# u by one Silu between two table loads, units with C in four VectorE instructions, eleven of a batch's products with C on GpSimd, and a ring of three

## The edit

- u: the clamp, the three passes of the exponential form and GpSimd's product are replaced by one Silu of ScalarE at unit 6 of the batch before. Silu is in another table set than exp and ln, so a table load stands ahead of it and another ahead of the next exponential. The wait for the last use of u moves to ScalarE with it.
- Units whose product with C is VectorE's: the scan is cut into one over two of the three blocks (550 elements) and one over the third (275), and the product into one over two blocks (548) and one over the third (274). The first product waits for the first scan, the second for the second.
- GpSimd makes the products of units 1, 4, 7, 10, 13, 17, 19, 22, 24, 27 and 29 (11 of 32), VectorE 21.
- `hc` has three buffers in place of four. The index of a buffer counts on from one batch to the next by 21 or 11 units.

```diff
@@ -103,11 +102,12 @@
 
         UN = 2 * NS
         LP = L + 1
-        POOL_N = [n for n in range(NS - 2) if n % 3 == 1]
-        NP = len(POOL_N)
-        ND = NS - NP
-        RING = 4
+        POOL_U = [1, 4, 7, 10, 13, 17, 19, 22, 24, 27, 29]
+        NP = len(POOL_U)
+        ND = UN - NP
+        RING = 3
         RINGP = 2
+        JA = J - 1
         HALVES = [(0, 512), (512, J * L)]
         SLOTS = 8
         AHEAD = 4
...
@@ -227,6 +226,7 @@
         dbu_ok = sem("dbu_ok")
         da_ok = sem("da_ok")
         scan_ok = sem("scan_ok")
+        part_ok = sem("part_ok")
         hc_full = sem("hc_full")
         hc_free = sem("hc_free")
         hp_full = sem("hp_full")
...
@@ -290,7 +290,7 @@
         X_LAST, O_LAST, S_LAST, E_LAST = nth("x", 2), nth("o", 2), nth("s", 1), nth("e", 1)
         BC, Z_LAST, T_LAST = nth("bc", 0), nth("z", 2), nth("t", 1)
         AHEAD_OF = {"s": -2, "l": -2, "o": -1, "z": 0, "x": 1, "dt": 1, "bc": 1, "p": 1, "e": 2, "t": 2}
-        SG_AT, SILU_AT, GATE_AT, DELTA0_AT, DELTA1_AT = (6, 9, 10, 11), 13, 0, 24, 0
+        SILU_AT, GATE_AT, DELTA0_AT, DELTA1_AT = 6, 0, 24, 0
         SOFT_AT = {20: (0, 0), 21: (0, 1), 29: (1, 0), 30: (1, 1)}
         LN_AT = {4: (0, 1), 14: (1, 4), 15: (4, 6), 20: (6, 7), 23: (7, 10), 24: (10, 11), 26: (11, 13)}
         LN_OPS = 13
...
@@ -343,18 +343,18 @@
             return not isinstance(i, int) or active(i, kind)
 
         def on_pool(u):
-            return u % NS in POOL_N
+            return u in POOL_U
 
         def on_dve(u):
             return not on_pool(u)
 
         def dve_units(i, u):
 
-            return 2 * ND * i + sum(1 for v in range(u) if not on_pool(v))
+            return ND * i + sum(1 for v in range(u) if not on_pool(v))
 
         def pool_units(i, u):
 
-            return 2 * NP * i + sum(1 for v in range(u) if on_pool(v))
+            return NP * i + sum(1 for v in range(u) if on_pool(v))
 
         def unit_at(i, u):
 
...
@@ -527,14 +527,6 @@
                     gp.wait_ge(dbu_ok, UN * (i - 1) + NS * k + NS)
                 gp.tensor_tensor(du[:, k, :, :], delta[:, k, :, :], u_s[:, :, :], ALU.mult).then_inc(du_ok, 1)
 
-            def times_sigmoid(i):
-
-                gp.wait_ge(sg_ok, i + 1)
-                if not is_first(i):
-                    gp.wait_ge(skip_ok, i)
-                    gp.wait_ge(du_ok, 2 * i)
-                gp.tensor_tensor(u_s[:, :, :], relx[:, :, :], absx[:, :, :], ALU.mult).then_inc(u_ok, 1)
-
             def times_b(i, u):
 
                 k, n = u // NS, u % NS
...
@@ -554,31 +546,28 @@
                                  b_all[k][:, n:n + 2, :].unsqueeze(2).to_broadcast([128, 2, J, L]),
                                  du[:, k, :, :].unsqueeze(1).to_broadcast([128, 2, J, L]), ALU.mult).then_inc(dbu_ok, 2)
 
-            def times_c(i, u):
+            def times_c(i, u, p):
                 k, n = u // NS, u % NS
-                if n == POOL_N[0]:
+                if u == min(v for v in POOL_U if v // NS == k):
                     gp.wait_ge(c_in[k], 16 * i + 16)
                 gp.wait_ge(scan_ok, UN * i + u + 1)
                 m = pool_units(0, u)
                 if not (is_first(i) and m < RINGP):
                     gp.wait_ge(hp_free, pool_units(i, u) - RINGP + 1)
-                gp.tensor_tensor(hp[:, m % RINGP, :].rearrange("p (j t) -> p j t", j=J), dbu_s[:, u % SLOTS, :, 1:LP],
+                gp.tensor_tensor(hp[:, (m + NP * p) % RINGP, :].rearrange("p (j t) -> p j t", j=J), dbu_s[:, u % SLOTS, :, 1:LP],
                                  c_all[k][:, n:n + 1, :].to_broadcast([128, J, L]), ALU.mult).then_inc(hp_full, 1)
 
             def body(i, p, g):
                 for u in range(UN):
                     if u == DELTA1_AT:
                         delta_du(i, 1)
-                    if u == SILU_AT and not is_last(i):
-                        times_sigmoid(i + 1)
                     if u == DELTA0_AT and not is_last(i):
                         delta_du(i + 1, 0)
                     if u % 2 == 0 and is_unit(i, u + AHEAD):
                         times_b(*unit_at(i, u + AHEAD))
                     if u and on_pool(u - 1):
-                        times_c(i, u - 1)
-
-            times_sigmoid(0)
+                        times_c(i, u - 1, p)
+
             delta_du(0, 0)
             gp.wait_ge(pads, 2)
             for u in range(0, AHEAD, 2):
...
@@ -744,21 +733,13 @@
                     act.wait_ge(sp_exp, c + 4)
                     act.activation(absx[:, :, :], absx[:, :, :], ACT.Ln, bias=1.0).then_inc(sp_ln, 1)
 
-            def sigmoid(b, step, x_last):
-
-                c = 3 * b
-                if step == 0:
-                    act.wait_ge(misc_free, x_last + 1)
-                    act.activation(absx[:, :, :], relx[:, :, :], ACT.Relu, bias=c_sat[:, :]).then_inc(sg_exp, 1)
-                elif step == 1:
-                    act.wait_ge(sg_exp, c + 1)
-                    act.activation(absx[:, :, :], absx[:, :, :], ACT.Exp, scale=-1.0, bias=c_sat[:, :]).then_inc(sg_exp, 1)
-                elif step == 2:
-                    act.wait_ge(sg_exp, c + 2)
-                    act.activation(absx[:, :, :], absx[:, :, :], ACT.Ln, bias=1.0).then_inc(sg_exp, 1)
-                else:
-                    act.wait_ge(sg_exp, c + 3)
-                    act.activation(absx[:, :, :], absx[:, :, :], ACT.Exp, scale=-1.0).then_inc(sg_ok, 1)
+            def silu(b, x_last):
+
+                act.wait_ge(misc_free, x_last + 1)
+                if not is_first(b):
+                    act.wait_ge(skip_ok, b)
+                    act.wait_ge(du_ok, 2 * b)
+                act.activation(u_s[:, :, :], relx[:, :, :], ACT.Silu).then_inc(u_ok, 1)
 
             def exps(i, u):
 
...
@@ -783,8 +764,8 @@
                     for n, kind, j, k in uses_at(i, u - 1):
                         b = AHEAD_OF[kind]
                         take(number(i, n), bank(i, n, p), kind, j, k, i + b, (p + b) % 2)
-                    if u in SG_AT and has(i, "x"):
-                        sigmoid(i + 1, SG_AT.index(u), number(i, X_LAST))
+                    if u == SILU_AT and has(i, "x"):
+                        silu(i + 1, number(i, X_LAST))
                     if u in SOFT_AT and has(i, "x"):
                         soft(i + 1, *SOFT_AT[u])
                     if u in LN2_AT and has(i, "o"):
...
@@ -802,8 +783,7 @@
                     exps(0, 0)
                 take(c, c % 2, kind, j, k, b, b)
                 if kind == "x" and j == 2:
-                    for step in range(4):
-                        sigmoid(0, step, c)
+                    silu(0, c)
                 if kind == "p" and j == 2:
                     soft(0, k, 0)
                     soft(0, k, 1)
...
@@ -955,12 +935,12 @@
                 if on_pool(u):
                     pe.wait_ge(hp_full, pool_units(i, u) + 1)
                     for a, b in HALVES:
-                        mm = pe.matmul(y_ps[:, a:b], ident[:, :], hp[:, pool_units(0, u) % RINGP, a:b], start=False, stop=last)
+                        mm = pe.matmul(y_ps[:, a:b], ident[:, :], hp[:, (pool_units(0, u) + NP * p) % RINGP, a:b], start=False, stop=last)
                     mm.then_inc(hp_free, 1)
                 else:
                     pe.wait_ge(hc_full, dve_units(i, u) + 1)
                     for a, b in HALVES:
-                        mm = pe.matmul(y_ps[:, a:b], ident[:, :], hc[:, (dve_units(0, u) + 2 * ND * p) % RING, a:b],
+                        mm = pe.matmul(y_ps[:, a:b], ident[:, :], hc[:, (dve_units(0, u) + ND * p) % RING, a:b],
                                        start=False, stop=last)
                     mm.then_inc(hc_free, 1)
 
...
@@ -1108,12 +1087,17 @@
                 k = u // NS
                 dve.wait_ge(dbu_ok, UN * i + u + 1)
                 dve.wait_ge(da_ok, UN * i + u + 1)
-                a = da_ps[:, u % 2, 0:J * LP]
                 b = dbu_s[:, u % SLOTS, :, :].rearrange("p j t -> p (j t)")
-                o = b if on_pool(u) else a
-                if k == 1:
-                    a, b, o = a[:, ::-1], b[:, ::-1], o[:, ::-1]
-                dve.tensor_tensor_scan(o, a, b, 0.0, ALU.mult, ALU.add).then_inc(scan_ok, 1)
+                if on_pool(u):
+                    parts = [(0, J * LP, scan_ok)]
+                else:
+                    parts = [(0, LP * JA, part_ok), (LP * JA, J * LP, scan_ok)]
+                for lo, hi, signal in parts:
+                    x, y = da_ps[:, u % 2, lo:hi], b[:, lo:hi]
+                    o = y if on_pool(u) else x
+                    if k == 1:
+                        x, y, o = x[:, ::-1], y[:, ::-1], o[:, ::-1]
+                    dve.tensor_tensor_scan(o, x, y, 0.0, ALU.mult, ALU.add).then_inc(signal, 1)
 
             def times_c(i, u, p):
                 k, n = u // NS, u % NS
...
@@ -1122,9 +1106,12 @@
                 m = dve_units(0, u)
                 if not (is_first(i) and m < RING):
```

(14 more changed lines are left out.)

## The computation

```python
def step(h, inp):                      # selective scan, one direction
    d_t, u_t, b_t, c_t = inp
    dA = jnp.exp(d_t[..., None] * A)
    h = h * dA + (d_t * u_t)[..., None] * b_t[:, None, :]
    y_t = jnp.einsum('bdn,bn->bd', h, c_t)
    return (h, y_t)
...
xc = conv(x_conv) + conv_b
u = silu(xc)
delta = softplus(einsum('blr,dr->bld', dt_in, dtw_k) + dtb_k)
y_gated = (y_dirs[0] + flip(y_dirs[1])) * z
h = h + y_gated @ out_proj_w.T
```

## Baseline

| | |
|---|---|
| time of the profiled execution | 3148.23 us |
| its span | 3146.5 us |
| TensorE / VectorE / ScalarE / GpSimd busy over the span | 91% / 87% / 74% / 87% |
| stretch 1500 to 2000 us: TensorE / VectorE / ScalarE / GpSimd busy | 467.8 / 484.0 / 398.4 / 484.4 us |
| the same stretch: double-width products with B on GpSimd (16 a batch) | 97 |
| the same stretch: idle of GpSimd before products with B, before products with C | 6.6 / 7.6 us |
| mean granted clock of TensorE over the span | 0.977 |
| GpSimd product with B, with C, for u (mean of one) | 3389 / 1782 / 1936 ns |

### Its profile

The page is one execution under the profiler, slowest core; times in us unless marked ns, Lnnn a source line. Parts: engine busy times, 40 slices in busy tenths (PEclk is TensorE's granted clock), DMA queues, the critical chain, the costliest instruction groups (busy, mean ns, idle before and its releaser), DMA issues. The chain is left out here.

```text
span 3146.5 us, 45987 instructions
## 1 busy us (share of the span) xinstructions
PE 2872.2 (91%) x12380; PEld 1883.9 (60%) x12380; DVE 2738.5 (87%) x2083; ACT 2343.6 (74%) x5870; POOL 2726.7 (87%) x1172
## 2 busy tenths in 40 slices
PE   6899999999999999999999999999999987579998
PEld 4555555555555555555555555555555554369998
DVE  3999999999999999999999999999999999843332
ACT  5778887877777787777877888787777776465554
POOL 4999999999999999999999999999999999324443
PEclk8999999999999999999999999999999999879999
DMA  5333333333333333333333333333333333412221
GB/s 187 126 112 126 136 135 122 119 134 135 122 113 118 129 135 124 135 135 135 132 126 119 126 135 135 122 119 134 135 123 113 111 116 124 131 42 66 66 68 51
DMA packets 72419, 375.45 MB, mean 119 GB/s; under 512 B 17738, under 2 KB 42884, under 8 KB 55492
## 3 DMA queue, kind: packets, MB, share of 16 engines
q1 hardware_dynamic: 63748, 351.30, 31.9%
q0 software_dynamic: 8512, 22.46, 2.5%
HBM read 343.01 MB, written 30.71 MB: 119 GB/s over the span
## 5 line engine op out<-in xcount | busy, mean ns | idle before, releaser
L553 POOL TENSOR_TENSOR dbu_s<-rows_bc,du 128x1644 f32<-128x1644 f32 x512 | 1729.6, 3389 | 35.0 <-POOL hp L565 22.6
L775 ACT ACTIVATE da_ps<-delta,a_neg 128x274 f32<-128x274 f32 x3072 | 1343.4, 479 | 444.6 <-DVE hc L1127 366.7
L1116 DVE TENSOR_TENSOR_SCAN da_ps<-da_ps,dbu_s 128x825 f32<-128x825 f32 x704 | 1313.5, 1866 | 36.2 <-POOL dbu_s L553 36.1
L963 PE MATMUL y_ps<-hc,ident 128*128 128x512 f32 (+1 forms) x2816 | 1138.1, 528 | 111.8 <-DVE hc L1127 111.2
L963 PEld LDWEIGHTS y_ps<-hc,ident 128*128 128x128 f32 x2816 | 511.8, 192 | 595.1 <-issue 380.4
L1127 DVE TENSOR_TENSOR hc<-da_ps,rows_bc 128x822 f32<-128x822 f32 x704 | 713.6, 1014 | 75.0 <-DVE da_ps L1116 2.8
L565 POOL TENSOR_TENSOR hp<-dbu_s,rows_bc 128x822 f32<-128x822 f32 x320 | 569.9, 1781 | 49.3 <-DVE dbu_s L1116 49.0
L1116 DVE TENSOR_TENSOR_SCAN dbu_s<-da_ps,dbu_s 128x825 f32<-128x825 f32 x320 | 596.8, 1865 | 0.0
L958 PE MATMUL y_ps<-hp,ident 128*128 128x512 f32 (+1 forms) x1280 | 494.6, 508 | 3.7 <-POOL hp L565 3.6
L958 PEld LDWEIGHTS y_ps<-hp,ident 128*128 128x128 f32 x1280 | 242.3, 190 | 205.6 <-issue 154.2
L904 PE MATMUL misc<-hx,inT 96*128 96x274 f32 x1152 | 287.1, 400 | 3.2 <-ACT hx L652 1.7
(11 more groups left out here) (152 smaller groups left out, 2968.6 us busy)
## 6 DMA issues: line engine op xcount, KB each, us to landing
rows_bc<-bc_rows SPq DMA_DIRECT2D x128, 2192.0 KB, 8.9
xt<-in_patches SPq DMA_DIRECT2D x32, 591.0 KB, 3.8
h<-h_s SPq DMA_DIRECT2D x32, 222.8 KB
xh<-h SPq DMA_DIRECT2D x32, 222.8 KB
rows<-xh SPq DMA_DIRECT2D x32, 148.5 KB
rows<-xh SPq DMA_DIRECT2D x32, 147.0 KB
rows_bc<-in_w_head SPq DMA_DIRECT2D x1, 4096.0 KB, 12.3
rows<-xh SPq DMA_DIRECT2D x32, 115.5 KB
```

Of the source, the lines that this page charges most:

```text
L553: gp.tensor_tensor(dbu_s[:, s:s + 2, :, 1:LP], b_all[k][:, n:n + 2, :].unsqueeze(2).to_broadcast([128, 2, J, L]), du[:, k, :, :].unsqueeze ...
L775: e = act.activation(da_ps[:, u % 2, LP * j + 1:LP * j + LP], delta[:, k, j, :], ACT.Exp, scale=a_neg[:, J * k + j, n:n + 1])
L963: mm = pe.matmul(y_ps[:, a:b], ident[:, :], hc[:, (dve_units(0, u) + 2 * ND * p) % RING, a:b], start=False, stop=last)
L1116: dve.tensor_tensor_scan(o, a, b, 0.0, ALU.mult, ALU.add).then_inc(scan_ok, 1)
```

## Timing with the edit

New time over old: 1.0627, so slower.

The changed kernel takes 3348.09 us (median of 4 runs, 3342.52 to 3348.89) against 3149.19 us before: the ratio is 1.0627 with a 95% interval of 1.0609 to 1.0645. It is 199 us slower, about 6.2 us in each of the 32 batches.

The account below looks back on a forecast made before the run. VectorE was taken to bound the batch loop: 54 us saved less some 50 us of waits gave 4 us, plus 3 us in the prologue; with the wait perhaps partly smaller, the forecast was 3138 us, between 3098 and 3185.

Parts of the forecast that it names:

- two table loads a batch: ScalarE, batch loop: four passes become load, Silu, load, 1.28 + 0.88 + 1.28 us, between the exponentials of units 7 and 8.
- VectorE's wait at unit 8: VectorE reaches unit 8 after 4.65 us, its exponentials are ready after 6.2 us: a wait of 1.6 us a batch.
- The prediction's 50 us: VectorE's wait of 1.6 us a batch for the exponentials of unit 8, some 50 us in all.
- A drain of some 0.5 us at each load: Slow side, ScalarE: each table load also drains the engine; this or the ring gives 3170 us; slower overall had 0.32.
- The cut into four instructions: VectorE, 21 units: 0.17 us of wait goes, two fixed parts cost 0.14 us; gain 0.03 us a unit, 0.6 a batch.
- GpSimd was said to need about 80 us a batch: GpSimd, batch loop: trades a 1.9 us pass for one of 1.8 us, needs about 80 us a batch, doesn't bind.
- the ring: Three `hc` buffers: should be free in time; slow side, holding products back adds 1 us a batch; slower overall had 0.32.
- VectorE sets the pace: Batch loop before the change: VectorE's 22 and 10 units and the gate's 1.2 us make 82.7 us a batch.

## Looking back

### Why the prediction was wrong

The kernel got 199 us slower where a gain of 11 us was forecast, and eight table loads a batch that the prediction didn't have are the main cause: without them the kernel took 3190.43 us in place of 3348.09.

**The step that failed: two table loads a batch.** The prediction took the price of the Silu as one load ahead of it and one ahead of the next exponential. The automatic placement did more. Before, the one set that ScalarE loaded at the start, named for exp and ln, served the whole loop. With the Silu in the loop there is a load ahead of it, one ahead of the next exponential, one more ahead of every Ln and again one ahead of the exponential behind it: ten loads a batch, 313 over the run at 1283 ns each. The set loaded for the exponentials can't have served the Ln, or these loads would not be there; which sets they were, the profile doesn't show. With nothing changed but one line that names the exp-and-ln set right behind each Silu, the loop has two loads a batch and the kernel takes 3190.43 us in place of 3348.09. So the eight unforeseen loads a batch cost 158 us of the 199. On the kernel before with nothing changed but the Silu, the same line took 189 us away (3412.39 to 3223.29 us): the loads had the larger price there. The Trainium skill, "ScalarE: Activation LUTs", section "Table sets: the hidden batching unit", lists one set with both exp and ln; that one set served 32 batches before, and two loads a batch once it was named, agrees with it.

**What the loads did.** VectorE, with scans and products back to back, had no slack in which a late ScalarE could hide. In the changed kernel it waited 133.6 us for exponentials in 16.9 batches, 7.9 us a batch. Ten loads take 12.8 us a batch of ScalarE, so part of them fell into time in which ScalarE was ahead.

**The price of the two loads that were foreseen.** The prediction put VectorE's wait at unit 8 at 1.6 us, as if ScalarE began the exponentials of unit 7 the moment unit 5 ended. In the changed kernel it did so within 0.1 us, and the wait was 1.70 us. With two loads a batch in place of ten it began 1.2 us after that, having waited 0.88 and 0.81 us for results of TensorE's work of unit 4, and VectorE waited 2.7 us. On the kernel before, the Silu with two loads cost 74 us, 2.3 us a batch, and the stall of 2.35 us a batch at this place makes 75 us. The prediction's 50 us was two thirds of it. A drain of some 0.5 us at each load, which the prediction named as a way to the slow side, isn't seen: the load starts 0.02 us after the exponentials end and the Silu 0.01 us after the load (1510.72 + 1.31, 1512.05, 1513.34). The Trainium skill, "ScalarE: Activation LUTs", section "What ACT_TABLE_LOAD costs", adds a drain of about 1380 ns to the 1283 ns of a load; the 1283 ns agree with the trace, the drain doesn't: load, Silu and load together took 3.5 us.

**The cut into four instructions was sized too small, and the gain arrived only in part.** The prediction gave a gain of 0.03 us a unit. A unit went from 2.89 to 2.79 us. The gap of 0.17 us between scan and product went, as reckoned, but the two more instructions cost 0.07 us and not 0.14: the two scans take 1.82 us to the next start where one took 1.79 us, and the two products 0.97 us where one took 0.93 us. VectorE's 0.1 us in 22 units make 70 us over 32 batches; the cut alone took the kernel from 3149.34 to 3110.75 us, 39 us.

**GpSimd was said to need about 80 us a batch, and so not to bind. That was 1.3 us too low.** With the cut alone GpSimd waited for VectorE 0.3 us a batch and the batch took 81.6 us: it needs 81.3. In the kernel before, the batch took 82.8 us and GpSimd's waits for VectorE were 1.5 us a batch, which gives 81.3 us again. Idle time that an engine spends on its own previous instruction, 0.2 us each time and 0.9 us a batch in the kernel before, belongs to what it needs; the busy time alone, 484.4 us in a stretch of 6.06 batches, gives 79.9 us. With the old way to u and an eleventh product GpSimd needed 83.3 us, and the kernel took 3167.45 us, slower than before although VectorE's own work was about 3 us a batch shorter. In the changed kernel the product for u goes (1.9 us) and the eleventh product comes (1.8 us), so by these runs GpSimd still needs 83.3 - 1.9 = 81.4 us: the moved product had little room to pay, and next to Silu, two loads and the cut, moving it (with the new units and the ring of three) cost 17.5 us (3172.93 to 3190.43 us).

**The stall and a full GpSimd add up.** The changed kernel with two loads takes 84.2 us a batch, more than GpSimd's 81.4 and more than VectorE's own 79.4 us and its 3.5 us of waits for exponentials (2.7 us at unit 8; the rest at units 26 and 28 in the batches looked at, where no load stands). GpSimd waited 44.8 us for scans in 17.8 batches, 2.5 us a batch, and VectorE waited in turn 20.6 us, 1.2 us a batch, at the gate for sums of TensorE, which itself waited 36.1 us for GpSimd's products. So each engine's delays reached the other. With the Silu and its two loads on the kernel before, GpSimd had slack: it waited 97.0 us for VectorE in 17.6 batches, and the loss was the stall alone. That a full GpSimd is what makes the difference is read from these waits; no run shows it by itself. Nor was the eleventh product, its new units or the ring of three tried alone, so the 17.5 us are not split between them; the traces have no idle time ahead of VectorE's products in the kernels with the ring of three, which speaks against the ring.

The whole account, by runs that each add one part (the third adds three at once): 3149 us; the Silu with two loads +74; the cut -50; the eleventh product, its units and the ring +17.5; eight more loads a batch +158; 3348 us. The terms hold in this order only: the eight loads cost 158 us here and 189 us on the kernel before, and the cut gained 50 us here and 39 us alone. What held of the prediction: VectorE sets the pace before, load, Silu and load delay the exponentials of unit 8, and the cut gains.

### What to carry to other kernels

Before a function of another table set goes into a loop, count the loads that the built program makes: the price can be not only the pair around the new function but every switch that the placement makes afterwards. Here, naming the wanted set right behind the foreign function brought it back to a pair. Place such a block by when the engine really arrives there (its waits for other engines in the units just before), not by when it could. When two engines are as close as here (VectorE at 82.8 us, GpSimd at 81.3 us a batch), work out what each needs from a run in which it never waits for the other, before shifting work between them.

### What the runs showed of the hardware

- A table load took 1283 ns each time, with 0.01 to 0.02 us of idle time ahead of it and behind it in the rows around the Silu and the layer norm's Ln; a switch to Silu and back, with 822 elements of Silu between, took 3.5 us.
- On VectorE a scan of 275 elements took 0.71 us, of 550 1.30 us and of 825 1.87 us; a product of 274 elements 0.43 us, of 548 0.71 us and of 822 1.01 us. Each next one started about 0.08 us before the end of the one before it if nothing held it. A product that depends on the scan right ahead of it started 0.10 us after that scan's end instead, and putting another independent instruction between the two took that away.
